# A layer of state-space scan and routed FFN on one core: steps moved between engines, and tokens ordered by class

## What was changed

- y: before, VectorE computed u2*D + yacc into yd, and a second operation multiplied it by silu(z). Now TensorE adds diag(D) times u2 into yacc, and one VectorE operation multiplies yacc by silu(z) into yg. ScalarE makes the two diagonals once.
- The product of the shared FFN, (g + sb3) * silu(s): in the first three sequences ScalarE copies g with its bias to SBUF (the new step "g") and GpSimd multiplies (the new step "hs"). The last sequence keeps the operation on VectorE.
- Halving of w_e2: by ScalarE (step "e2h"), no longer by VectorE; w_e2 has an SBUF tile of its own.
- The transposed normalised tokens (xT) are written by class, the token's position modulo 8, so that an expert's product reads its tokens as contiguous columns. The copy of the FFN's sum (fo) puts them back in order.
- In the tables: ScalarE's xn2 goes from unit 6 to 7, its gelu visit from 13 to 14, its fo from 15 to 17; x1 (step "wo") and its statistics on VectorE from unit 4 to 5; the experts' second products on TensorE to unit 16, for the third sequence behind the output product of the fourth. The "warm" and "hot" products, whose results nothing uses, are split up and placed anew, and the two z steps of the first two sequences change places.

```diff
 
 FIRST = {
-    "PE": [("warm", 0), ("cols", 0), ("tr1", 0), ("u0a", 0), ("u0b", 0), ("u1a", 0), ("u1b", 0), ("xd", 0),
-           ("dt0", 0), ("row0", 0), ("row1", 0), ("row2", 0), ("row3", 0), ("tr1", 1)],
+    "PE": [("warm", 10), ("cols", 0), ("tr1", 0), ("u0a", 0), ("u0b", 0), ("u1a", 0), ("u1b", 0), ("warm", 3), ("xd", 0), ("warm", 3),
+           ("dt0", 0), ("row0", 0), ("warm", 2), ("row1", 0), ("row2", 0), ("row3", 0), ("tr1", 1)],
     "ACT": [("cols", 0), ("tr1", 0), ("a_exp", 0), ("u0", 0), ("u1", 0), ("soft", 0), ("xd", 0), ("sp0", 0), ("exp", 0)],
...
 
 EARLY = {
-    "PE": {0: [("dt1", 0)], 4: [("cols2", 0)], 5: [("tr1", 2)], 9: [("tr1", 3)], 10: [("z0", 0), ("z1", 0)],
-           11: [("bias", 0), ("hot", 8)], 14: [("hot", 12)], 50: [("hot", 12)], 54: [("hot", 8)], 57: [("hot", 4)]},
-    "DVE": {0: [("tr1", 1)], 4: [("cols2", 0)], 11: [("bias", 0)]},
-    "ACT": {1: [("sp1", 0)], 4: [("xres", 0)], 5: [("tr1", 2)], 9: [("tr1", 3), ("xres", 1)], 10: [("z", 0)],
-            13: [("xres", 2)], 14: [("xres", 3)]},
-    "POOL": {2: [("wdt1", 0)], 13: [("gate0", 0)]}, "SP": {},
+    "PE": {0: [("dt1", 0)], 4: [("cols2", 0)], 5: [("tr1", 2)], 9: [("tr1", 3)], 10: [("z0", 1), ("z1", 1)],
+           11: [("hot", 8)], 12: [("bias", 0)], 14: [("hot", 12)], 50: [("hot", 12)], 54: [("hot", 8)], 57: [("hot", 4)]},
+    "DVE": {0: [("tr1", 1)], 4: [("cols2", 0)], 13: [("bias", 0)]},
+    "ACT": {1: [("sp1", 0)], 3: [("u", 1)], 4: [("xres", 0)], 5: [("tr1", 2), ("diag", 0)], 9: [("tr1", 3), ("xres", 1)], 10: [("z", 1)],
+            12: [("e2h", 0)], 13: [("xres", 2)], 14: [("xres", 3)]},
+    "POOL": {2: [("wdt1", 0)]}, "SP": {},
 }
 
...
 
 FFN = {
-    "PE": {4: ["wo"], 8: ["tr2"], 10: ["s0", "s1"], 11: ["g0", "g1"], 13: ["eu0", "eu1"], 14: ["fo0", "fo1"],
-           15: ["fo2"], 21: ["bt"]},
-    "ACT": {6: ["xn2"], 8: ["tr2"], 10: ["s"], 13: ["eu"], 15: ["fo"]},
-    "DVE": {-8: ["y0"], 0: ["y1"], 4: ["wo", "ln2"], 11: ["g0", "g1"], 22: ["bt"]},
-    "POOL": {-7: ["gate0"], 1: ["gate1"], 5: ["fac2"], 8: ["x1b"]},
+    "PE": {4: ["wo"], 8: ["tr2"], 10: ["s0", "s1"], 11: ["g0", "g1"], 13: ["eu0", "eu1"], 15: ["fo0"],
+           16: ["fo1", "fo2"], 21: ["bt"]},
+    "ACT": {7: ["xn2"], 8: ["tr2"], 10: ["s"], 12: ["g"], 14: ["eu"], 17: ["fo"]},
+    "DVE": {-8: ["y0"], 0: ["y1"], 5: ["wo", "ln2"], 22: ["bt"]},
+    "POOL": {6: ["fac2"], 8: ["x1b"], 13: ["hs"]},
     "SP": {22: ["store"]},
 }
 
 LAST = {
-    "PE": [("acc", 3), ("bt", 2), ("wo", 3), ("hot", 24), ("tr2", 3), ("s0", 3), ("s1", 3), ("eu0", 3), ("eu1", 3), ("g0", 3),
+    "PE": [("acc", 3), ("wo", 3), ("fo1", 2), ("fo2", 2), ("bt", 2), ("hot", 10), ("tr2", 3), ("s0", 3), ("s1", 3), ("eu0", 3), ("eu1", 3), ("g0", 3),
            ("g1", 3), ("fo0", 3), ("fo1", 3), ("fo2", 3), ("bt", 3)],
-    "ACT": [("silu", 3), ("tr2", 3), ("s", 3), ("gelu", 3), ("eu", 3), ("fo", 3), ("store", 3)],
-    "DVE": [("y1", 3), ("gate1", 3), ("wo", 3), ("ln2", 3), ("bt", 2), ("xn2", 3), ("g0", 3), ("g1", 3), ("bt", 3)],
+    "ACT": [("fo", 2), ("silu", 3), ("tr2", 3), ("s", 3), ("gelu", 3), ("eu", 3), ("fo", 3), ("store", 3)],
+    "DVE": [("y1", 3), ("wo", 3), ("ln2", 3), ("xn2", 3), ("bt", 2), ("g0", 3), ("g1", 3), ("bt", 3)],
     "POOL": [("fac2", 3), ("x1b", 3)],
...
         yield from EARLY[engine].get(u, [])
         for c in range(SEQS):
             at = u - N * (c - 1)
-            yield from ((s, c) for s in PROJ[engine].get(at, []) if c >= 1)
+            yield from ((s, 0 if c == 1 and s[0] == "z" else c) for s in PROJ[engine].get(at, [])
+                        if c >= 1 and (s, c) != ("u", 1))
         for c in range(SEQS):
-            yield from ((s, c) for s in FFN[engine].get(u - N * (c + 1), []) if (s, c) != ("gate0", 0))
+            yield from ((s, c) for s in FFN[engine].get(u - N * (c + 1), []))
...
         hc = sb("hc", [128, HCS, 2, T])
         h_sb, hcp = (sb(n, [128, 2, T]) for n in ("h_sb", "hcp")) if ON_POOL else (None, None)
-        yd, yg = sb("yd", [128, HALF, T]), sb("yg", [128, HALF, T])
-        taps = yd[:, :, :].rearrange("p h t -> p (h t)").rearrange("p (e k) -> p e k", k=TAPS)
-        w_e2 = yg[:, :, :].rearrange("p h t -> p (h t)").rearrange("p (e c) -> p e c", e=EXPERTS)
+        w_e2, yg = sb("w_e2", [128, EXPERTS, 128]), sb("yg", [128, HALF, T])
+        taps = yg[:, :, :].rearrange("p h t -> p (h t)").rearrange("p (e k) -> p e k", k=TAPS)
         x1, x1b = sb("x1", [128, CH, D]), sb("x1b", [128, CH, D])
         xn2, xT = sb("xn2", [128, CH, D]), sb("xT", [128, T])
         hs1 = sb("hs1", [128, HALF, T])
+        gs = [xn2[:, :, :].rearrange("p c d -> p (c d)"), misc[:, :]]
         he = sb("he", [128, EXPERTS, 2 * CLASS])
...
             if b >= 2:
                 eng.wait_ge(scan_ok, 2 * (N * (b - 2) + PAIRS * (hf + 1)))
             on.tensor_tensor(out=wdt[:, b % 2, hf], in0=dt[:, b % 2, hf], in1=u2[:, b % 2, hf], op=ALU.mult).then_inc(wdt_ok, 1)
-
-        def gate(eng, on, b, hf):
-
-            eng.wait_ge(yd_ok, 2 * b + hf + 1)
-            eng.wait_ge(gz_ok[b % 2], 2 * (b // 2) + hf + 1)
-            if b == 0:
-                eng.wait_ge(e2h_ok, 1)
-            if b >= 1:
-                eng.wait_ge(x1_ok, b)
-            on.tensor_tensor(out=yg[:, hf, :], in0=yd[:, hf, :], in1=gz[:, b % 2, hf], op=ALU.mult).then_inc(yg_ok, 1)
 
         def store(eng, b, jj):
...
                     weigh(pool, nc.gpsimd, b, int(s[-1]))
-                elif s in ("gate0", "gate1"):
-                    gate(pool, nc.gpsimd, b, int(s[-1]))
                 elif s == "fac2":
                     pool.wait_ge(mv2_ok, CH * (b + 1))
...
                     tt(out=shift2[:, b, :], in0=shift2[:, b, :], in1=k_mone[:, b, :], op=ALU.mult).then_inc(fac2_ok, 1)
+                elif s == "hs":
+                    for hf in range(HALF):
+                        pool.wait_ge(gs_ok, 2 * b + hf + 1)
+                        pool.wait_ge(hs1_ok, 2 * b + hf + 1)
+                        tt(out=hs1[:, hf], in0=gs[hf], in1=hs1[:, hf], op=ALU.mult).then_inc(hs_ok, 1)
                 elif s == "x1b":
...
                     fn(cols[:, 0:VECS1], m[:, 0:VECS1], ACT.Identity).then_inc(cols_ok, 1)
                     act.wait_ge(cols_ok, 1)
                     act.sem_inc(freed[k], 1)
+                elif s == "diag":
+                    act.wait_ge(cols2_ok, 1)
+                    for hf in range(HALF):
+                        fn(d_diag[:, hf], ident[:, :], ACT.Identity, scale=d_col[:, hf:hf + 1]).then_inc(diag_ok, 1)
+                elif s == "e2h":
+                    act.wait_ge(in_w_ffn, 16 * 10)
+                    fn(w_e2h[:, :, :], w_e2[:, :, :], ACT.Identity, scale=0.5).then_inc(e2h_ok, 1)
                 elif s == "a_exp":
                     act.wait_ge(in_w_scan, 16)
...
                         act.wait_ge(xT_ok, b)
+                        act.wait_ge(hs_ok, 2 * b)
                     for c in range(CH):
                         fn(xn2[:, c, :], x1[:, c, :], ACT.Identity, scale=inv2[:, b, c:c + 1],
...
                     m, k = full(s, b)
-                    fn(xT[:, :], m[:, :], ACT.Identity).then_inc(xT_ok, 1)
+                    fn(of_class(xT[:, :]), m[:, :].rearrange("p (i j) -> p j i", j=8), ACT.Identity).then_inc(xT_ok, 1)
                     act.wait_ge(xT_ok, b + 1)
...
                         act.wait_ge(hs1_ok, 2 * b + hf + 1)
+                        act.sem_inc(freed[k], 1)
+                elif s == "g":
+                    for hf in range(HALF):
+                        m, k = full(f"g{hf}", b)
+                        if b >= 1:
+                            act.wait_ge(hs_ok, 2 * b)
+                        fn(gs[hf], m[:, :], ACT.Identity, bias=sb3_col[:, hf:hf + 1]).then_inc(gs_ok, 1)
+                        act.wait_ge(gs_ok, 2 * b + hf + 1)
                         act.sem_inc(freed[k], 1)
                 elif s == "eu":
...
                     m, k = full(s, b)
-                    fn(fo[:, :], m[:, :], ACT.Identity).then_inc(fo_ok, 1)
+                    fn(fo[:, :].rearrange("p (i j) -> p i j", j=8), m[:, :].rearrange("p (j i) -> p i j", j=8),
+                       ACT.Identity).then_inc(fo_ok, 1)
                     act.wait_ge(fo_ok, b + 1)
...
             def accumulate(g):
 
                 b, hf, p = parts(g)
-                if g < UNITS - 1:
-                    pe.wait_ge(hcp_ok if on_pool(g) else hc_ok, multiplied(g))
                 if g == 0:
                     pe.wait_ge(xnT_ok, 2)
                 elif p == 0:
-                    pe.wait_ge(yd_ok, 2 * b + hf)
+                    pe.wait_ge(yg_ok, 2 * b + hf)
+                if p == PAIRS - 1:
+                    pe.wait_ge(diag_ok, HALF)
+                    mm(yacc[:, :], d_diag[:, hf], u2[:, b % 2, hf], start=False, stop=False)
+                if g < UNITS - 1:
...
                         e = 4 * int(s[2]) + i
```

(59 more changed lines are left out.)

## The computation

```python
x = x + mamba(layernorm(x))            # the residuals of the block are inside mamba
x = x + ffn(layernorm(x))

def mamba(x):                          # B=4, L=512, D=128, E=256 channels, N=16 states
    xn = layernorm(x) * ln_g + ln_b
    u, z = split(xn @ W_in)
    u2 = silu(causal_conv(u, conv_w, 4 taps) + conv_b)
    dt_lo, Bm, Cm = split(u2 @ W_xp)
    dt = softplus(dt_lo @ W_dt + b_dt)
    # for every step t, channel e and state n:
    #   h = exp(dt_t * A) * h + (dt_t * u2_t) * B_t;   y_t = sum over n of h * C_t
    y = (y + u2 * D_param) * silu(z)
    return x + res_scale * (y @ W_out)

def ffn(x):
    shared = (silu(x @ sw1 + sb1) * (x @ sw3 + sb3)) @ sw2 + sb2
    out = sum over k in (0, 1) of expert e = (11 * t + 7919 * k) % 8:
              gelu(x_t @ w1[e] + b1[e]) @ w2[e] + b2[e]
    return (shared + out / 2) / 2
```

## Baseline

| | before |
|---|---|
| median of 3 runs (range) | 307.98 us (307.23 to 308.72) |
| profiled execution, its own time | 307.74 us |
| span in the profile | 305.9 us |
| busy: PE (TensorE) | 262.3 us, 86% |
| busy: DVE (VectorE) | 248.7 us, 81% |
| busy: POOL (GpSimd) | 222.8 us, 73% |
| busy: ACT (ScalarE) | 187.8 us, 61% |
| granted TensorE clock, mean | 0.944 |
| stretch 170 to 232 us, busy of 62.0 us | DVE 56.16, PE 54.13, POOL 53.37, ACT 41.08 us |
| stretch 280 to 306 us, busy of 26.0 us | PE 19.61, DVE 6.27, ACT 6.14, POOL 2.49 us |

### One profiled run, no edit

The page is one execution under the profiler, slowest core; times in us unless marked ns, Lnnn a source line. Parts: engine busy times, 40 slices in busy tenths (PEclk is TensorE's granted clock), DMA queues, the critical chain, the costliest instruction groups (busy, mean ns, idle before and its releaser), DMA issues.

```text
span 305.9 us, 2899 instructions
## 1 busy us (share of the span) xinstructions
PE 262.3 (86%) x824; PEld 135.6 (44%) x824; DVE 248.7 (81%) x312; ACT 187.8 (61%) x277; POOL 222.8 (73%) x132
## 2 busy tenths in 40 slices
PE   3878998976999988698999869989889587898893
PEld 3423442334563433335544424336456243466762
DVE  1948869997999988989799898997999999973410
ACT  1336776999574839985748279959442647562150
POOL 4073896979899969998879597988797998710300
PEclk9996699998799999699999978899999799999999
DMA  6826992057765000478840021696700100000101
GB/s 190 219 60 225 393 387 95 10 153 250 256 226 215 0 1 9 139 240 300 247 175 0 0 43 56 228 320 233 263 0 2 34 1 1 0 0 3 34 0 34
DMA packets 25484, 38.56 MB, mean 126 GB/s; under 512 B 1710, under 2 KB 8675, under 8 KB 25468
## 3 DMA queue, kind: packets, MB, share of 16 engines
q1 hardware_dynamic: 25088, 38.18, 38.0%
q0 software_dynamic: 96, 0.07, 0.2%
q10 hardware_dynamic: 284, 0.13, 0.1%
HBM read 37.06 MB, written 1.31 MB: 125 GB/s over the span
## 4 chain that ended last, share of the span: by engine, by line
PE 49%; DVE 27%; issue 12%; ACT 9%; DMA 1%; POOL 0%; SPq 0%; DVEq 0%; ACTq 0%
PE yacc L638 17%; DVE h L812 13%; PE bank L690 9%; DVE hc L834 5%; PE bank L742 4%; DVE h_sb L812 3%; PE bank L737 3%; ACT decay L466 2%; PE bank L723 2%; PE yacc L654 2%; PE bank L761 2%; PE bank L753 2%; DMA xin<-in_L_attn_x_dram 1%; ACT L491 1%; PE bank L697 1%
## 5 line engine op out<-in xcount | busy, mean ns | idle before, releaser
L378 POOL TENSOR_TENSOR drive<-wdt,bcbc 128x1024 f32<-128x1024 f32 x63 | 147.4, 2357 | 21.0 <-DVE h L812 13.1
L466 ACT ACTIVATE decay<-dt,a_neg 128x512 f32<-128x512 f32 x128 | 85.8, 686 | 65.1 <-DVE h_sb L812 40.1
L812 DVE TENSOR_TENSOR_SCAN h<-decay,drive 128x512 f32<-128x512 f32 x94 | 110.6, 1215 | 13.9 <-ACT decay L466 11.6
L638 PE MATMUL yacc<-hc,ident 128*128 128x512 f32 x192 | 98.9, 642 | 14.2 <-DVE hc L834 10.4
L638 PEld LDWEIGHTS yacc<-hc,ident 128*128 128x128 f32 x192 | 37.3, 208 | 60.7 <-issue 36.3
L834 DVE TENSOR_TENSOR hc<-h,bcbc 128x1024 f32<-128x1024 f32 x46 | 56.3, 1224 | 1.6
L388 POOL TENSOR_TENSOR hcp<-h_sb,bcbc 128x1024 f32<-128x1024 f32 x16 | 37.6, 2352 | 10.1 <-DVE h_sb L812 10.1
L812 DVE TENSOR_TENSOR_SCAN h_sb<-decay,drive 128x512 f32<-128x512 f32 x32 | 37.3, 1206 | 0.3 <-DVE cols L862 0.2
L690 PE MATMUL bank<-xnT,w_conv 128*128 128x512 f32 x64 | 30.6, 625 | 1.1 <-DVE w_conv L846 1.1
L638 PE MATMUL yacc<-hcp,ident 128*128 128x512 f32 x64 | 30.1, 592 | 0.0
L456 ACT ACT_TABLE_LOAD x18 | 23.1, 1283 | 1.3
(11 more groups left out here) (114 smaller groups left out, 266.1 us busy)
## 6 DMA issues: line engine op xcount, KB each, us to landing
bcbc<-bc_scratch SPq DMA_DIRECT2D x64, 512.0 KB, 5.9
xin<-in_L_attn_x_dram SPq DMA_DIRECT2D x8, 128.0 KB, 4.5
out_dram<-res SPq DMA_DIRECT2D x7, 128.0 KB, 2.5
yd<-in_L_attn_conv_w_dram SPq DMA_DIRECT2D x1, 512.0 KB, 5.0
w_e<-in_L_ffn_w_dram SPq DMA_DIRECT2D x1, 512.0 KB
yg<-in_L_ffn_w_dram SPq DMA_DIRECT2D x1, 512.0 KB
w_s<-in_L_ffn_sw_dram SPq DMA_DIRECT2D x3, 128.0 KB
w_in<-in_L_attn_W_in_dram SPq DMA_DIRECT2D x1, 256.0 KB, 3.8
```

Source lines behind the costliest of these rows:

```text
L378: nc.gpsimd.tensor_tensor(out=drive[:, g % DRIVES], in0=wdt[:, b % 2, hf].unsqueeze(1).broadcast_to([128, 2, T]), in1=bcbc[:, 2 * p:2 * p ...
L466: fn(decay[r % DECAYS][:, :], dt[:, b % 2, hf, :], ACT.Exp, scale=a_neg[:, hf, n:n + 1]).then_inc(decay_ok, 1)
L638: ins = mm(yacc[:, :], ident[:, :], product(g)[:, k], start=(p == 0 and k == 0), stop=(TURN[g] % PAIRS == PAIRS - 1 and k == 1))
L812: v.tensor_tensor_scan((h_sb if on_pool(g) else first)[:, k], decay[r % DECAYS][:, :], drive[:, g % DRIVES, k], 0.0, ALU.mult, ALU.add).th ...
```

## A guess before measuring

The loop was taken to go at VectorE's pace, won where VectorE works or waits less. In-loop 4.5 + 2.1 + 6 + 2 - 3, about 11.6 us, and about 4 at the end, from 308.0: 292.5 us, 286 to 300.

## On the chip

The edit saved 3.5% of the run time.

The changed kernel takes 296.83 us (median of 6 runs, 295.07 to 299.26) against 307.37 us before: the ratio is 0.9651 (95% interval 0.9606 to 0.9697), 10.5 us faster. The profiled execution, 299.26 us, is the longest of the six and has the lowest granted TensorE clock of them, 0.943; the shortest has 0.961. Differences between kernels go by the ratios, which leave out slow runs, while a median given beside them is of all runs.

What follows compares the result with a forecast made beforehand.

Steps and rivals of the forecast that it cites:

- The work taken off VectorE: In the loop: six gating products of the shared FFN leave VectorE, 4.5 us, and the halving of w_e2, 2.1 us.
- Decay waits: VectorE's waits for ScalarE's decays in the loop: gelu and normalisation visits moved, buffers last longer, 6 of 11.6 us back.
- x1 a unit later: In the loop: reading x1 a unit later takes 2 of VectorE's 4.8 us of waits for the output product.
- What is lost again: In the loop: GpSimd's two gating products between drives and TensorE's two diag products a sequence, minus 3 us.
- The end: After the loop, all on the path: quicker expert products, one y operation for two, FFN blocks moved; together about 4 us.
- the first two: At the end: sixteen expert products reading in order, 1.9 us back; one operation instead of two behind the last sum, 0.75 us.
- The third: At the end: two blocks of the third sequence's FFN go behind the output product, about 1.5 us.
- The strongest way to the other side: GpSimd's products before the drives stall three sequences by 2.5 us each, diag products add, decay waits stay: 312 us; slower 0.06.

## Afterwards

### Why the time fell, and by less than the terms of the forecast had it

The forecast was 292.5 us (286 to 300) from 308.0 us; measured were 296.8 us, so the direction and the range held, and 10.5 us came of 15.5.

The main cause of the 10.5 us, as far as the runs show it, is the order of work, and not the work taken off VectorE. With ScalarE's gelu visit, its second normalisation, GpSimd's factors and x1 put back at their old units the changed kernel took 300.3 us, by the ratios 3.5 us more. With the tables of the first sequence, the halving of w_e2 and the order at the end put back it took 303.3 us, by the ratios 5.5 us more; in its trace the first y operation comes 3.3 us later (about 1.1 of them there before any instruction differs), 1.0 us more is lost around the halving, and 1.78 us ahead of the last sum. Against that, the way y was changed cost 4 us: with y as before the rest of the change took 292.7 us.

- **The work taken off VectorE (forecast: 4.5 us for six gating products, 2.1 us for the halving) was over-counted.** With the gating product back on VectorE, and GpSimd's product and ScalarE's copy gone, the kernel took 298.5 us, 0.6 us more by the ratios, which is within the scatter; the far ends of the intervals are 3.9 us apart, so the full 4.5 us is not there. Which waits gave way is shown less well: beside a run with the same work on VectorE as the changed kernel, and a like clock, its waits for decays are 3.1 us shorter and those for sums 1.0 us. A busy time taken off an engine counts only where no other engine ends last right behind it. The halving was hidden in part as well: it stood behind ScalarE's silu(z) visit, and without it a decay wait of 1.59 us comes out there. Put back, it cost 1.0 us at that place, a wait of 0.9 us for the experts' biases included, in place of 2.1. VectorE's operation in the trace of the changed kernel:

```profile
74.82 1.23 DVE L826 TENSOR_TENSOR_SCAN h<-decay,drive 128x512 f32<-128x512 f32 x1 [1.59 <-ACT decay L467]
```

- **Decay waits (forecast: 6 of 11.6 us back): the mechanism held, but such waits do not reach the end one for one.** Of the 11.6 us, three waits behind the gelu visit made 5.9 us and two behind the normalisation 2.3 us. All five are gone; in the trace before, the scan after a gelu visit reads

```profile
212.87 1.23 DVE L812 TENSOR_TENSOR_SCAN h<-decay,drive 128x512 f32<-128x512 f32 x1 [1.97 <-ACT decay L466]
```

 Moved back, that visit and the three other steps brought the decay waits from 7.8 to 13.6 us, which is 5.8 us, about what was forecast, and the waits for the output product from 2.2 to 5.2 us. Yet the kernel took only 3.5 us more. Against the kernel before, the decay waits fell by 3.8 us in all. The longest of them, 2.79 us, went by a move that the forecast left out of its sum, silu(u) of the second sequence one unit later: before, ScalarE stood 2.08 us ahead of the second half of that visit, as TensorE's product was not there yet; now it runs both halves back to back.

```profile
42.50 0.69 ACT L472 ACTIVATE u<-bank,cols 128x512 f32<-128x512 f32 x1 [2.08 <-PE bank L690]
```

 With that visit and the rest of the first sequence's tables put back the same scan waited 3.04 us. Other waits came up instead, among them the 1.59 us above, three of 0.8 us behind the silu visit of the shared FFN, and 1.84 us behind a later silu(u).
- **x1 a unit later (forecast: 2 of 4.8 us) was right as to the wait.** The wait for the output product is 2.2 us, all of it in the last sequence. What that alone gave in time was not measured.
- **What is lost again (forecast: 3 us, put to GpSimd's two products and TensorE's two diag products together): the size was about right, the place was not.** GpSimd's drives were late by 1.0 us in the whole run. The loss is TensorE's: the diag product needs nothing but u2 and the diagonal, yet it stood ahead of the last pair of each half's sum, in the queue that VectorE was about to wait for. With seven of the eight products at the fifth place of their half instead of the last the kernel took 293.4 us, 3.0 us less than as changed. VectorE's wait for the sums was 11.3 us in the trace of the changed kernel, its longest execution, 5.0 to 6.8 us in four runs that kept the products' place, and 4.0 us with them moved. y's shorter chain on VectorE and GpSimd did not pay for it: in the loop the gates were off the critical path, and GpSimd's 8.9 us could come back without a loss that shows.
- **The end (forecast: 1.9 + 0.75 + 1.5 us): the first two were right.** Expert products that read in order took 1.78 us for sixteen instead of 3.73 us, and y's one operation saved 0.78 us; from the last sum to the end there are 24.3 us, 27.0 before. Putting the tokens back in their own order cost 2.0 us there and 1.0 us in all, within the scatter. The third, two blocks of FFN products set behind the output product, shortened the queue ahead of the last sum: put back, it was 1.78 us longer. But VectorE was ready for that sum 8.9 us earlier than before and the sum only 5.8 us earlier, so its wait rose from 2.95 to 6.08 us all the same. Of this, 1.70 us is a granted clock of 0.68 ahead of the sum in the profiled execution, and 0.86 us the diag product.

The strongest way to the other side, GpSimd's products stalling each sequence by 2.5 us, did not come about. What stays open: putting parts back in five runs accounts for 6.6 of the 10.5 us, with intervals of about 2 us to either side. The exchange of the first two sequences' z steps and the later units of the experts' second products were not put back, and whether the rest lies there, in parts that cover for one another or in the scatter is not shown.

### What to carry to other kernels

Where one engine hands sums to another, place each product by when its operands are ready, and keep out of the queue ahead of the sum whatever does not belong to its last operands: seven products cost 3 us more at the end of a sum than in its middle. Before counting busy time taken off an engine as a gain, look at what would end next behind it, and put a part back alone to see what it is worth. And compare waits only between traces of like executions: here VectorE's wait for the sums was 11.3 us in the kernel's longest execution, and some 6 us in other runs with the diag products at the same place.

### What the runs showed of the hardware

A TensorE product that reads every eighth float32 column of SBUF took 233 ns (3.73 us for sixteen), one that reads the same columns in runs of 64 took 111 ns (1.78 us). The Trainium skill, SBUF — State Buffer, under "Door 1: The DMA port swizzle", says that an access which crosses to another 16-byte line pays a penalty; these reads are 32 bytes apart, and the trace agrees.

Writes to PSUM are another matter: the experts' second products wrote every eighth float32 column before and runs of 64 after, and took 1.80 us for sixteen both times. The same passage of the Trainium skill has it that any non-contiguous access to PSUM slows matmuls down much; for these writes the measurement differs, and it decides. ScalarE's copies of 128x512 that now read PSUM with a stride of eight or 64 columns took 585 to 597 ns, 597 ns before.
